# Relation weights in parts, a transpose six groups later, roots before gathers, and a branch moved ahead of a wait

## The chip, the core and the metric
The program runs on one core of a Trainium2 chip. The metric is the device time in microseconds of one execution of the whole program; lower is better. The core has five engines that run their own instruction queues in order and meet through semaphores: TensorE (PE, with its weight loads as PEld), VectorE (DVE), ScalarE (ACT), GpSimd (POOL) and SyncE (SP), which here only issues DMAs.

## The reference
A relational graph layer over 3,125 nodes and 53,125 edges sorted by destination, and then a mixture of experts in which one pair of experts serves all tokens.

```python
h = layernorm(x)                                    # LN1, 3125 x 256
transformed = einsum('ni,rio->rno', h, weight)      # 16 relations
out = segment_sum(transformed[rel_type, src] * norm, dst)
x = x + out
z = layernorm(x)                                    # LN2; a constant 8-expert router on mean(z)
y = einsum('ne,end->nd', w_dense, gelu(z @ W1 + b1) @ W2 + b2)
x = x + (layernorm(y + z) * gamma + beta)
```

All inputs are float32. The kernel needs float32 accuracy, so most products are split into high and low parts.

## The kernel before
The graph layer is computed the other way round: per node and relation the normalised rows of the sources are summed first, and the sums are multiplied by the relation's weights afterwards. Edges stand in 416 tiles of 128, and three tiles are a *group*, 139 groups in all. The nodes stand in 25 tiles of 128 (`x`, `xn`), which LN1 takes in six blocks (`XBLOCKS`).

**LN1.** DVE takes statistics and moments of a block, GpSimd `(var + eps) ** -0.5` (lines 470 and 471), DVE the biases, ScalarE writes `xn` (613), and SyncE stores it to `xn_d` in DRAM, from which all later gathers read. The first two groups (`RAW` = 2, six tiles) don't wait for that: they gather raw rows of `x` (463 with `x_in`), and DVE (864 to 881) and ScalarE (633, 643) normalise them. `RAW_BEHIND` says behind which block's roots on GpSimd each of those six gathers stands. Then GpSimd waits for `xn_stored` and gathers group after group; from group 4 on it waits until the `lo` parts of the group four before are there, since `gath` has room for four groups.

**A group.** ScalarE writes the `hi` part of each gathered tile, scaled by the edge's weight (656), DVE the `lo` part (995), DVE a one-hot selection `sel` (989), and TensorE sums edges into nodes with twelve products (1408) in PSUM. DVE adds the node that two groups share (1005, `carry`), and ScalarE copies the sums to a ring in SBUF (669, `evacuate`): that of group g - 1 ahead of group g's hi parts up to group 4, and that of group g - 2 behind them from group 6 on. TensorE waits for `evacuated` before it reuses PSUM two groups on.

**The transform.** Between the sums of groups TensorE multiplies finished node tiles by the relation weights `w` (1430), six *units* at most in a group; a unit is one relation and one half of the 256 inputs, 32 for a node tile. Group 3's six units are the first. `PLAN` fixes them ahead. Further behind, LN2 follows on DVE and ScalarE, and TensorE transposes its rows (`xl_tile`, 1439), which ScalarE keeps (`keep`, 679).

**Filler.** `keep_busy` (1445) issues products whose result isn't used: `WARMED` says how many before which group's sums, `WARMED_LAST` before the first transform. In the profile one float32 product of it counts as two.

**Other work on the queues.** The first experts' biases `b1` are transposed on TensorE behind group 2 (1460) and copied by ScalarE in group 3 (700). Both wait for `consts_in`, three small loads (382 to 384), which SyncE issues behind the sixteen loads of `w` (381). Behind the loop comes a branch (`general`) that falls through for this input; ScalarE, TensorE and the others each load `flag` and branch. Then the router runs with its exponential (741), and the two experts' products (1354 to 1356).

Of the kernel before, what the change touches and what calls it, by code (L numbers as in the profile page):

```python
# [13 lines left out]
P = 128  # L14
N_NODES, D = 3125, 256
N_RELS = 16
# [5 lines left out]
KH = D // P  # L22

OFF = P // 2
NT = -(-(N_NODES + OFF) // P)
# [53 lines left out]

RAW_BEHIND = (1, 2, 3) + (5,) * (GT * RAW - 3)  # L80

# [32 lines left out]
KEYS = P * N_RELS  # L114
NEWTON = 11
KEPT_BUSY = 8

WARMED = {0: 8, 1: 6, 2: 6, 3: 6, 4: 6}
WARMED_LAST = 6
# [5 lines left out]
def gnn_ffn(nc, x_in, src_in, dst_in, rel_in, norm_in, w_in, wr_in, br_in, w1_in, b1_in, w2_in, b2_in,  # L125
# [7 lines left out]
    with ctx:  # L133
# [14 lines left out]
        def sem(name):  # L148
            return ctx.enter_context(nc.semaphore(name))
# [141 lines left out]
        src_here, dst_here, rel_here, norm_here = sem("src_here"), sem("dst_here"), sem("rel_here"), sem("norm_here")  # L291
        consts_in, bc_in, w_here = sem("consts_in"), sem("bc_in"), sem("w_here")
        x_zeroed, rows_filled, ident_ready = sem("x_zeroed"), sem("rows_filled"), sem("ident_ready")
# [56 lines left out]
        def rows_of(t):  # L350
            return LAST if t == NT - 1 else P

        block = ctx.enter_context(nc.Block())

# [10 lines left out]
        def _(sp):  # L365
# [6 lines left out]
            sp.dma_start(x[0:full, NT - 1, :], x_in[N_NODES - LAST:N_NODES - LAST + full, :]).then_inc(x_in_sem[-1], 16)  # L372
            sp.dma_start(x[full:LAST, NT - 1, :], x_in[N_NODES - LAST + full:N_NODES, :]).then_inc(x_in_sem[-1], 16)
            for b, (t0, t1) in enumerate(XBLOCKS):
                sp.wait_ge(xn_ready, t1)
                if b == 0:
                    sp.dma_start(xn_d[0:P - OFF, :], xn[OFF:P, 0, :]).then_inc(xn_stored, 16)
                first = max(t0, 1)
                sp.dma_start(xn_tiles[:, first - 1:t1 - 1, :], xn[:, first:t1, :]).then_inc(xn_stored, 16)
            for r in range(N_RELS):  # L380
                sp.dma_start(w[:, r, :, :], w_in[r].rearrange("(h p) o -> p h o", p=P)).then_inc(w_here, 16)  # L381
            sp.dma_start(b1_rows[:], b1_in.rearrange("e (j p) -> (e j) p", p=P)).then_inc(consts_in, 16)
            sp.dma_start(wr[:], wr_in.rearrange("(h p) e -> p h e", p=P)).then_inc(consts_in, 16)
            sp.dma_start(br[:], br_in.unsqueeze(0)).then_inc(consts_in, 16)
            sp.dma_start(gamma[:], gamma_in.unsqueeze(0).to_broadcast([P, D])).then_inc(bc_in, 16)
            sp.dma_start(beta[:], beta_in.unsqueeze(0).to_broadcast([P, D])).then_inc(bc_in, 16)


# [196 lines left out]
        def _(act):  # L585
# [96 lines left out]
            for gr in range(NGR):  # L682
                if gr < RAW:
                    raw_root(gr)
                if gr == 1:

                    act.wait_ge(xn_stored, 16 * len(XBLOCKS) + 16)
                    raw_rows_all(1)
                    act.wait_ge(places_ready, 1)
                if 1 <= gr <= EARLY:  # L690
                    evacuate(gr - 1)
                split_hi(gr)
                for t in range(NT):
                    if gr == DONE_AT[t] + 3:
                        root(t)
                if gr > EARLY + 1:
                    evacuate(gr - 2)
                if gr == 3:
                    act.wait_ge(b1_tp, 1)
                    nc.scalar.activation(b1t[:], bank[6][:, 0:N_EXPERTS * NF], ACT.Copy).then_inc(b1t_ready, 1)  # L700
                for t in range(NT):
                    if gr == DONE_AT[t] + 6:
                        keep(t)
            evacuate(NGR - 2)
            evacuate(NGR - 1)
            for t in range(NT):
                if DONE_AT[t] + 3 >= NGR:
                    root(t)
                if t == NT - 1:
                    nc.scalar.activation(warm[:, 0:1], ident[0:1, 0:1], ACT.Exp)  # L710
                if DONE_AT[t] + 6 >= NGR:
                    keep(t)
# [3 lines left out]
            with act.If(general):  # L716
                with act.Fori(0, NT) as t:
# [17 lines left out]
                    for h in range(KH):  # L735
                        nc.scalar.activation(acc[:, h, bass.ds(t * P, P)], bank[1][:, h * P:(h + 1) * P], ACT.Copy,
                                             accum_out=mean_sum[:, h, bass.ds(t, 1)]).then_inc(fb_xlt, 1)


# [59 lines left out]
        def _(dve):  # L799
# [337 lines left out]
            with dve.If(general):  # L1137
# [36 lines left out]
                dve.wait_ge(part_ready, 2)  # L1174
                dve.wait_ge(last_sum, 2)

# [170 lines left out]
        def _(pe):  # L1347
# [65 lines left out]
            def transform(units):  # L1413
                for u in range(*units):
# [9 lines left out]
                    if t == 0 and k == 0:  # L1424
                        pe.wait_ge(w_here, 16 * N_RELS)
                        pe.wait_ge(ring_zeroed, 2)
                    r, h = divmod(k, KH)
                    col = t * P % RN
                    n = rows_of(t)
# [17 lines left out]
            for gr in range(NGR):  # L1447
# [7 lines left out]
                for t in range(NT):  # L1455
                    if gr == DONE_AT[t] + 4:
                        xl_tile(t)
                if gr == 2:
                    pe.wait_ge(consts_in, 48)
# [15 lines left out]
            general = pe.value_load(flag[0:1, 0:1], min_val=0, max_val=1)  # L1475
            pe.wait_ge(xl_ready, NT)
            sum_last()
            xl_tile(NT - 1)

            with pe.If(general):  # L1480
                pe.wait_ge(fb_const, 2)
                pe.wait_ge(xlt_ready, KH * NT + KH)
                with pe.Fori(0, NT) as t:
# [27 lines left out]
                pe.wait_ge(fb_kept, NT + 1)  # L1511
                sum_last()

# [73 lines left out]
```

## Time and profile before

| | us |
|---|---|
| median of 3 runs | 767.61 (766.94 to 768.32) |
| profiled execution | 769.64 |
| its span, first to last instruction | 767.8 |
| TensorE busy | 717.5 (93%) |
| GpSimd busy | 491.6 (64%) |
| DVE busy | 474.7 (62%) |
| ScalarE busy | 456.7 (59%) |
| mean granted clock of TensorE | 0.984 |

A busy TensorE isn't TensorE at its peak, since matrix products are pipelined, and the shares average stages with different limits. What counts is which wait ends last in a stage. Stages, by the trace: LN1 and the first gathers to 35 us, the group loop from there to 575, the rest of the last node tiles' transforms to 597, and the router and the experts to the end. "Landing" is the time from a DMA's issue to its semaphore.

### The profile page before, as it was taken

How to read it: one execution, taken by the hardware profiler on the slowest of the kernel's cores; microseconds unless marked ns; L12 is line 12 of the kernel's file. 1: busy time of each engine (PE TensorE's matmuls, PEld its weight loads, DVE VectorE, ACT ScalarE, POOL GpSimd, SP SyncE). 2: the span in 40 equal slices, each digit the busy share in tenths (PEclk: the TensorE clock that was granted, in tenths of full speed). 3: DMA queues.
4: the chain of work that ended last, by engine and by line, in shares of the span. 5: the costliest groups of instructions: out<-in, count | busy, mean ns of one | idle time of the engine just before them, and what ended most of it. 6: DMA issues, size and time to landing. Idle time of an engine off the chain costs nothing.

```text
span 767.8 us, 16174 instructions
## 1 busy us (share of the span) xinstructions
PE 717.5 (93%) x4677; PEld 667.0 (87%) x4677; DVE 474.7 (62%) x1233; ACT 456.7 (59%) x925; POOL 491.6 (64%) x517
## 2 busy tenths in 40 slices
PE   1679899999999999999999999999999889999993
PEld 1569799999998999989999998999998789999993
DVE  5754667775666665666665665566541587766763
ACT  4744775676667567667666766766750664553550
POOL 5667777777777777777777777777730172443441
PEclk9989999999999999999999999999999899999997
DMA  8963333333333333333333333333326200000001
GB/s 269 295 214 97 99 101 104 98 96 106 102 100 104 101 103 105 103 102 101 104 102 105 101 104 104 104 103 105 104 56 219 71 1 26 28 14 27 27 15 34
DMA packets 38913, 75.93 MB, mean 99 GB/s; under 512 B 8012, under 2 KB 23066, under 8 KB 38838
## 3 DMA queue, kind: packets, MB, share of 16 engines
q0 software_dynamic: 19968, 54.55, 24.8%
q1 hardware_dynamic: 18358, 19.60, 7.8%
q10 hardware_dynamic: 512, 0.85, 0.4%
q8 instruction: 38, 0.62, 0.3%
q14 instruction: 37, 0.30, 0.1%
HBM read 68.56 MB, written 6.41 MB: 98 GB/s over the span
## 4 chain that ended last, share of the span: by engine, by line
PE 56%; POOL 15%; issue 11%; DMA 7%; DVE 4%; ACT 3%; SPq 2%; ACTq 0%; POOLq 0%; DVEq 0%
PE ps L1430 25%; POOL gath L463 15%; PE ps L1408 13%; PE ps L1354 6%; PE ps L1355 6%; PE ps L1356 6%; DMA gath<-xn_d,idx_col 5%; SPq L381 1%; DVE lo L995 1%; DMA br<-in_L_ffn_br_dram 1%; DVE stat L820 1%; DMA x<-in_x_dram 1%; ACT hi L656 1%; ACT xn L613 1%; ACT ring L669 1%
## 5 line engine op out<-in xcount | busy, mean ns | idle before, releaser
L463 POOL DMA_INDIRECT gath<-xn_d,idx_col x410 | 406.7, 992 | 131.3 <-issue 112.7
L1430 PE MATMUL ps<-w,ring 128*128 128x256 f32 (+1 forms) x1600 | 372.5, 382 | 1.2 <-issue 1.1
L1430 PEld LDWEIGHTS ps<-w,ring 128*128 128x128 f32 (+1 forms) x1600 | 294.3, 191 | 37.5 <-issue 1.7
L656 ACT ACTIVATE hi<-gath,norm_col 128x256 fp32r<-128x256 f32 x416 | 193.9, 504 | 132.1 <-DMA gath<-xn_d,idx_col 71.6
L995 DVE SCALAR_TENSOR_TENSOR lo<-gath,norm_col,hi 128x256 fp32r<-128x256 f32 x416 | 186.8, 479 | 43.1 <-ACT hi L656 42.4
L1408 PE MATMUL ps<-sel,hi 128*128 128x176 f32 (+1 forms) x832 | 181.4, 300 | 4.1 <-ACT ring L669 3.2
L1408 PE MATMUL ps<-sel,lo 128*128 128x176 f32 (+1 forms) x832 | 161.5, 275 | 0.0
L669 ACT ACTIVATE ring<-ps 128x896 f32 (+1 forms) x139 | 129.4, 931 | 29.0 <-issue 14.0
L1408 PEld LDWEIGHTS ps<-sel,hi 128*128 128x128 f32 x832 | 135.7, 193 | 11.3 <-ACT ring L669 4.7
L1005 DVE TENSOR_TENSOR ps<-ps,ring 128x32 f32<-128x32 f32 x138 | 29.9, 217 | 162.1 <-PE ps L1408 95.4
L1408 PEld LDWEIGHTS ps<-sel,lo 128*128 128x128 f32 x832 | 127.3, 193 | 0.0
L989 DVE TENSOR_TENSOR sel<-iota,ps 128x576 fp32r<-128x576 f32 (+1 forms) x139 | 103.3, 743 | 0.6
L779 ACT ACTIVATE g<-ps,b1s 128x256 f32<-128x256 f32 (+1 forms) x104 | 42.5, 459 | 62.3 <-PE ps L1356 58.9
L1238 DVE TENSOR_TENSOR g_lo<-g,g_hi 128x512 fp32r<-128x512 f32 (+1 forms) x52 | 48.9, 964 | 24.7 <-ACT g_hi L785 24.7
L1354 PE MATMUL ps<-xs_hi,w_lo 128*128 128x256 f32 (+1 forms) x208 | 59.4, 286 | 1.9 <-DVE xs_lo L1186 1.0
L1355 PE MATMUL ps<-xs_lo,w_hi 128*128 128x256 f32 (+1 forms) x208 | 59.0, 284 | 0.0
L1356 PE MATMUL ps<-xs_hi,w_hi 128*128 128x256 f32 (+1 forms) x208 | 58.9, 283 | 0.0
L1354 PE MATMUL ps<-w_hi,g_lo 128*128 128x256 f32 x200 | 56.7, 284 | 1.1 <-DVE b2c L1283 1.1
L1355 PE MATMUL ps<-w_lo,g_hi 128*128 128x256 f32 x200 | 56.6, 283 | 0.0
L1356 PE MATMUL ps<-w_hi,g_hi 128*128 128x256 f32 x200 | 56.6, 283 | 0.0
L518 POOL TENSOR_TENSOR var_eps<-mv,eps 128x2 f32<-128x2 f32 (+1 forms) x14 | 2.7, 193 | 77.4 <-DVE mv L1257 69.3
L1354 PEld LDWEIGHTS ps<-xs_hi,w_lo 128*128 128x128 f32 x208 | 40.2, 193 | 2.6 <-issue 1.7
(185 smaller groups left out, 625.6 us busy)
## 6 DMA issues: line engine op xcount, KB each, us to landing
gath<-xn_d,idx_col POOLq DMA_INDIRECT x410, 2.8
w<-in_L_gnn_weight_dram SPq DMA_DIRECT2D x16, 256.0 KB, 6.5
w_all<-in_L_ffn_W_dram SPq DMA_DIRECT2D x8, 512.0 KB, 6.8
out_dram<-o SPq DMA_DIRECT2D x10, 256.0 KB, 2.1
x<-in_x_dram SPq DMA_DIRECT2D x2, 640.0 KB, 7.7
xn_d<-xn SPq DMA_DIRECT2D x2, 640.0 KB, 3.6
w_raw<-in_L_ffn_W_dram SPq DMA_DIRECT2D x2, 512.0 KB, 4.4
x<-in_x_dram SPq DMA_DIRECT2D x1, 768.0 KB, 7.9
```

Of the source, the lines that this page charges most:

```text
L463: nc.gpsimd.indirect_dma_start(out=gath[:, slot, :], out_offset=None, in_=table, in_offset=bass.IndirectOffsetOnAxis(ap=idx_flat[:, j:j + ...
L656: nc.scalar.activation(hi[:, j % (2 * GT), :], gath[:, j % (4 * GT), :], ACT.Copy, scale=norm_flat[:, j:j + 1]).then_inc(hi_ready, 1)
L669: nc.scalar.activation(agg[:, :, :, bass.ds(at0, n)], window, ACT.Copy).then_inc(evacuated, 1)
L779: last = nc.scalar.activation(g[:, u % 2, v, 0:m], bank[u][:, v * TG:v * TG + m], ACT.Gelu, bias=b1s[:, q:q + 1])
L989: V.tensor_tensor(sel[:, gr % 2, 0:n, :], iota[:].unsqueeze(1).to_broadcast([P, n, WK]), win_flat[:, GT * gr:GT * gr + n].unsqueeze(2).to_ ...
L995: V.scalar_tensor_tensor(out=lo[:, j % (2 * GT), :], in0=gath[:, j % (4 * GT), :], scalar=norm_flat[:, j:j + 1], in1=hi[:, j % (2 * GT), : ...
L1238: V.tensor_tensor(g_lo[:, b, 2 * u:2 * u + 2, 0:m], g[:, u % 2, :, 0:m], g_hi[:, b, 2 * u:2 * u + 2, 0:m].bitcast(F32), ALU.subtract).then ...
L1354: mm(out_ap, a_lo, b_hi, start=first, stop=False)
L1355: mm(out_ap, a_hi, b_lo, start=False, stop=False)
L1356: return mm(out_ap, a_hi, b_hi, start=False, stop=last)
L1408: done = mm(sums(gr)[:, h, cols], part[:, j % (2 * GT), h * P:(h + 1) * P], sel[:, gr % 2, i, 0:n], start=first and part is hi, stop=last ...
L1430: done = mm(bank[4 + t % 2][0:n, 0:D], agg[:, h, r, col:col + n], w[:, r, h, :], start=k == 0, stop=k == UNITS - 1)
```

## The change
Four things move. The relation weights are loaded in seven parts: four relations behind the stores of `xn`, then the five small loads, and then two relations at a time, each part behind the landing of the last gather of groups 0 to 5. TensorE waits for each part before the first unit that uses it. The biases' transpose moves from group 2 to group 9, and its copy on ScalarE from group 3 to group 10. `RAW_BEHIND` moves the six raw gathers one block back or more, to behind blocks 2, 3, 5, 5, 5 and 5. The six filler products before group 4 are left out. And the branch: TensorE takes it ahead of its wait for the last rows of LN2, and ScalarE ahead of its last copies.

```diff
-RAW_BEHIND = (1, 2, 3) + (5,) * (GT * RAW - 3)
+RAW_BEHIND = (2, 3) + (5,) * (GT * RAW - 2)
+W_EARLY, W_STEP = 4, 2
+W_PARTS = 1 + (N_RELS - W_EARLY) // W_STEP
-WARMED = {0: 8, 1: 6, 2: 6, 3: 6, 4: 6}
+WARMED = {0: 8, 1: 6, 2: 6, 3: 6}
...
+        def w_part(r):
+            return 0 if r < W_EARLY else 1 + (r - W_EARLY) // W_STEP
...
+            def load_weights(part):
+                for r in range(N_RELS):
+                    if w_part(r) == part:
+                        sp.dma_start(w[:, r, :, :], w_in[r].rearrange("(h p) o -> p h o", p=P)
+                                     ).then_inc(w_here[part], 16)
...
-            for r in range(N_RELS):
-                sp.dma_start(w[:, r, :, :], w_in[r].rearrange("(h p) o -> p h o", p=P)).then_inc(w_here, 16)
+            load_weights(0)
...
+            for part in range(1, W_PARTS):
+                j = GT * part - 1
+                sp.wait_ge(gathered[j % (4 * GT)], 16 * (j // (4 * GT)) + 16)
+                load_weights(part)
...
-                if gr == 3:
+                if gr == 10:
                     act.wait_ge(b1_tp, 1)
...
-                if DONE_AT[t] + 6 >= NGR:
+                if DONE_AT[t] + 6 >= NGR and t < NT - 1:
                     keep(t)
...
+            keep(NT - 1)
...
-                        pe.wait_ge(w_here, 16 * N_RELS)
                         pe.wait_ge(ring_zeroed, 2)
                     r, h = divmod(k, KH)
+                    if t == 0 and h == 0 and (r == 0 or w_part(r) > w_part(r - 1)):
+                        pe.wait_ge(w_here[w_part(r)], 16 * (W_EARLY if w_part(r) == 0 else W_STEP))
...
-                if gr == 2:
+                if gr == 9:
                     pe.wait_ge(consts_in, 48)
...
             pe.wait_ge(flag_ready, 1)
             general = pe.value_load(flag[0:1, 0:1], min_val=0, max_val=1)
-            pe.wait_ge(xl_ready, NT)
-            sum_last()
-            xl_tile(NT - 1)
-
             with pe.If(general):
...
+            pe.wait_ge(xl_ready, NT)
+            sum_last()
+            xl_tile(NT - 1)
```

**GpSimd in LN1.** Line 463 (480 in the changed kernel) is a gather, 470 and 471 (487, 488) a block's root. Before, behind block 1's root:

```order
L463 DMA gath<-in_x_dram,idx_col 128x256
L470 TENSOR_TENSOR ve_79<-mv_78,eps 128x6
L471 TENSOR_TENSOR rstd_80<-ve_79,minus_half 128x6
L463 DMA gath<-in_x_dram,idx_col 128x256
L470 TENSOR_TENSOR ve_79<-mv_78,eps 128x5
L471 TENSOR_TENSOR rstd_80<-ve_79,minus_half 128x5
L463 DMA gath<-in_x_dram,idx_col 128x256
L470 TENSOR_TENSOR ve_79<-mv_78,eps 128x4
L471 TENSOR_TENSOR rstd_80<-ve_79,minus_half 128x4
L470 TENSOR_TENSOR ve_79<-mv_78,eps 128x2
L471 TENSOR_TENSOR rstd_80<-ve_79,minus_half 128x2
L463 DMA gath<-in_x_dram,idx_col 128x256 x3
```

The changed kernel, behind the same root:

```order
L487 TENSOR_TENSOR ve_79<-mv_78,eps 128x6
L488 TENSOR_TENSOR rstd_80<-ve_79,minus_half 128x6
L480 DMA gath<-in_x_dram,idx_col 128x256
L487 TENSOR_TENSOR ve_79<-mv_78,eps 128x5
L488 TENSOR_TENSOR rstd_80<-ve_79,minus_half 128x5
L480 DMA gath<-in_x_dram,idx_col 128x256
L487 TENSOR_TENSOR ve_79<-mv_78,eps 128x4
L488 TENSOR_TENSOR rstd_80<-ve_79,minus_half 128x4
L487 TENSOR_TENSOR ve_79<-mv_78,eps 128x2
L488 TENSOR_TENSOR rstd_80<-ve_79,minus_half 128x2
L480 DMA gath<-in_x_dram,idx_col 128x256 x4
```

Each of the first three gathers has moved behind at least one more root; the third has passed two blocks, and four gathers now stand behind block 5.

**TensorE between groups 2 and 3.** The table's loads of group 3 (`place_t`), the biases' transpose (1460) and the filler (1445, 1464 in the changed kernel). Before:

```order
L1393 TENSOR_LOAD place_t
L1393 ISA x2
L1393 TENSOR_LOAD place_t
L1393 ISA x2
L1460 MATMUL ps<-ident,b_rows 128x32
L1445 MATMUL ps<-ones,ident 128x128 x6
```

The changed kernel:

```order
L1411 TENSOR_LOAD place_t
L1411 ISA x2
L1411 TENSOR_LOAD place_t
L1411 ISA x2
L1464 MATMUL ps<-ones,ident 128x128 x6
```

The transpose no longer stands between group 2's products and group 3's filler and products; it stands behind group 9's.

**TensorE between groups 3 and 4.** The filler of the first transform, the transform (1430, 1449) and group 4's first products (1408, 1426). Before:

```order
L1445 MATMUL ps<-ones,ident 128x128 x6
L1430 MATMUL ps<-w,ring 128x256 x6
L1445 MATMUL ps<-ones,ident 128x128 x6
L1408 MATMUL ps<-sel,hi 128x176 x2
```

The changed kernel:

```order
L1464 MATMUL ps<-ones,ident 128x128 x6
L1449 MATMUL ps<-w,ring 128x256 x6
L1426 MATMUL ps<-sel,hi 128x176 x2
```

The filler between the transform and group 4's products is gone.

**ScalarE behind the branch.** The end of the branch, the copies of the last rows (679, 696 in the changed kernel) and the router's exponential (741, 760). Before:

```order
L716 UNCONDITIONAL_BRANCH
L741 ACTIVATE rt<-ps,rt 1x8
L748 TENSOR_LOAD top_i
L748 ISA x2
```

The changed kernel:

```order
L733 UNCONDITIONAL_BRANCH
L696 ACTIVATE acc,mean_sum<-ps 128x128 x2
L760 ACTIVATE rt<-ps,rt 1x8
L767 TENSOR_LOAD top_i
```

The two copies of the last node tile, which stood ahead of the branch, now stand behind it.

## Rows read from the trace of the kernel before

**Rows 1.** The page, part 4: shares of the chain that ended last.
```profile
PE 56%; POOL 15%; issue 11%; DMA 7%; DVE 4%; ACT 3%; SPq 2%; ACTq 0%; POOLq 0%; DVEq 0%
```

**Rows 2.** Timeline, TensorE: start us, us, instruction [idle before <-releaser].
```profile
44.50 0.39 PE L1408 MATMUL ps<-sel,lo 128*128 128x192 f32 x2
48.11 0.31 PE L1460 MATMUL ps<-ident,b_rows 32*128 32x32 f32 x1 [3.22 <-DMA br<-in_L_ffn_br_dram]
48.35 2.93 PE L1445 MATMUL ps<-ones,ident 128*128 128x128 f32 x12
...
53.15 0.51 PE L1408 MATMUL ps<-sel,lo 128*128 128x192 f32 x2
...
57.84 1.50 PE L1445 MATMUL ps<-ones,ident 128*128 128x128 f32 x12
```

**Rows 3.** Timeline, the other engines, 42 to 58 us.
```profile
42.70 1.28 DVE L995 SCALAR_TENSOR_TENSOR lo<-gath,norm_col,hi 128x256 fp32r<-128x256 f32 x3 [1.47 <-ACT hi L656]
...
47.26 1.30 DVE L995 SCALAR_TENSOR_TENSOR lo<-gath,norm_col,hi 128x256 fp32r<-128x256 f32 x3 [1.47 <-ACT hi L656]
...
53.15 0.96 POOL L463 DMA_INDIRECT gath<-xn_d,idx_col  x1 [0.30 <-issue]
...
55.52 1.28 DVE L995 SCALAR_TENSOR_TENSOR lo<-gath,norm_col,hi 128x256 fp32r<-128x256 f32 x3 [1.49 <-ACT hi L656]
...
57.55 1.14 POOL L463 DMA_INDIRECT gath<-xn_d,idx_col  x1 [3.45 <-DVE lo L995]
```

**Rows 4.** Stretches: window, us, busy us (count) by engine, granted clock, DMA, GB/s.
```profile
45.00:48.00 3.00, 0.00 (x0) 0.00 (x0) 1.53 (x5) 2.09 (x4) 2.19 (x3) 0.76 1.03 321
80.00:84.00 4.00, 1.79 (x14) 1.45 (x13) 3.08 (x13) 3.02 (x6) 3.09 (x4) 1.00 0.37 102
84.00:88.00 4.00, 3.94 (x10) 3.22 (x11) 3.05 (x8) 2.25 (x5) 3.08 (x4) 0.57 0.31 94
```

**Rows 5.** Timeline, GpSimd in LN1 and the first gathers.
```profile
14.16 1.20 POOL L463 DMA_INDIRECT gath<-in_x_dram,idx_col  x1 [2.05 <-ACT idx_col L618]
...
15.68 1.36 POOL L471 TENSOR_TENSOR rstd<-ve,minus_half 128x6 f32<-128x6 f32 x1
...
20.20 1.03 POOL L463 DMA_INDIRECT gath<-in_x_dram,idx_col  x1 [0.19 <-issue]
...
23.71 1.43 POOL L463 DMA_INDIRECT gath<-in_x_dram,idx_col  x1 [0.18 <-issue]
...
31.17 0.95 POOL L463 DMA_INDIRECT gath<-xn_d,idx_col  x1 [3.51 <-DMA xn_d<-xn]
```

**Rows 6.** Line 463, gathers issued before 31 us, then from 31 to 50.
```profile
DMA to landing us min/median/max: 4.0/4.2/4.4
...
DMA to landing us min/median/max: 3.6/6.1/6.7
```

**Rows 7.** Timeline, ScalarE and DVE in LN1.
```profile
23.84 3.04 ACT L613 ACTIVATE xn<-x,nb,rstd 128x256 f32<-128x256 f32 x6
...
24.58 1.08 DVE L864 BATCH_NORM_STATS2 raw_stat<-gath 128x6 f32<-128x256 f32 x3
...
29.73 0.29 DVE L910 TENSOR_SCALAR behind<-first_row,ring_ends 128x139 f32<-128x139 f32 x1
```

**Rows 8.** Line 463, gathers from 57 to 466 us.
```profile
L463 POOL DMA_INDIRECT gath<-xn_d,idx_col x315: 952/957/1972, 57.6 to 465.8; - x158
...
DMA to landing us min/median/max: 2.7/2.8/5.0
```

**Rows 9.** Timeline near group 112, ScalarE and TensorE.
```profile
470.87 0.51 ACT L656 ACTIVATE hi<-gath,norm_col 128x256 fp32r<-128x256 f32 x1 [2.95 <-DMA gath<-xn_d,idx_col]
...
472.57 0.46 PE L1408 MATMUL ps<-sel,hi 128*128 128x176 f32 x2 [0.55 <-ACT ring L669]
```

**Rows 10.** Timeline, ScalarE before the exponential of the router.
```profile
601.81 0.26 ACT L741 ACTIVATE rt<-ps,rt 1x8 f32<-1x8 f32 x1 [0.42 <-issue]
```

**Rows 11.** Stretches, gathers of line 463 alone: busy us (count), clock, DMA.
```profile
161.00:215.00 54.00, 41.70 (x41) 1.00 0.36 101
...
463.00:565.00 102.00, 77.69 (x80) 1.00 0.36 103
```

More of the change, by code:

```diff
@@ L291, in gnn_ffn @@
         src_here, dst_here, rel_here, norm_here = sem("src_here"), sem("dst_here"), sem("rel_here"), sem("norm_here")
-        consts_in, bc_in, w_here = sem("consts_in"), sem("bc_in"), sem("w_here")
+        consts_in, bc_in = sem("consts_in"), sem("bc_in")
+        w_here = [sem(f"w_here{p}") for p in range(W_PARTS)]
         x_zeroed, rows_filled, ident_ready = sem("x_zeroed"), sem("rows_filled"), sem("ident_ready")
@@ L1174, in _ @@
                 dve.wait_ge(part_ready, 2)
-                dve.wait_ge(last_sum, 2)
             n_route = [0]
@@ L1475, in _ @@
             general = pe.value_load(flag[0:1, 0:1], min_val=0, max_val=1)
-            pe.wait_ge(xl_ready, NT)
-            sum_last()
-            xl_tile(NT - 1)
             with pe.If(general):
                 pe.wait_ge(fb_const, 2)
-                pe.wait_ge(xlt_ready, KH * NT + KH)
+                pe.wait_ge(xlt_ready, KH * NT)
                 with pe.Fori(0, NT) as t:
@@ L1511, in _ @@
                 pe.wait_ge(fb_kept, NT + 1)
-                sum_last()
+                pe.wait_ge(fb_xlt, KH * NT + KH)
+            pe.wait_ge(xl_ready, NT)
+            sum_last()
+            xl_tile(NT - 1)
             pe.wait_ge(wr_ready, 1)
```

## The prediction

> **What bounds the kernel now.** I read the page's chain first, then timelines of the first 60 us, then one late stretch in which the chain passes through a gather. The chain runs 56% through TensorE, but also 15% through the issue of gathers on GpSimd and 5% through their landing [rows 1]. So two engines pace the group loop in turn. GpSimd takes three gathers a group, a median 0.957 us each and about 0.30 us between two. From 57.55 to 465.8 us stand 315 of them, 1.300 us each, and none waits longer than that 0.3 [rows 3, 8]. TensorE enters this stretch ahead of the gathers and is caught by them at its end: at 470.87 ScalarE has idled 2.95 us for the gather issued at 465.8, the evacuation behind it in its queue comes late, and TensorE's products of group 112 follow at 472.57, after an idle 0.55 us [rows 9]. Behind that point the chain is TensorE alone. So the reader is to see that GpSimd sets the start of group 112: what counts at the end is how much earlier it starts to gather for group 8, not how much TensorE gains.
>
> **The biases' transpose and the weights.** TensorE ends group 2's products at 44.50 + 0.39 = 44.89 and then stands before the biases' transpose until 48.11, 3.22 us, for constants queued behind 4 MB of relation weights [rows 2]. Behind that wait are group 3's twelve warm-up products and its sums. In the idle time the granted clock falls, to a mean of 0.76 in 45 to 48 us [rows 4], between the levels of 2.4 and 1.2 GHz, and the twelve take 2.93 us instead of the 1.50 of group 4's [rows 2]. Group 3's sums end at 53.15 + 0.51 = 53.66.
>
> The change takes the transpose on to group 9. What is late next is group 3's split, whose lo parts end at 47.26 + 1.30 = 48.56 [rows 3]. Group 2's ended at 42.70 + 1.28 = 43.98, its products 0.91 us later [rows 2, 3]. The same 0.91 puts group 3's end at 49.47, **4.19 us earlier**. Behind it is one chain: carry, evacuation, hi parts, group 4's lo parts (55.52 + 1.28 = 56.80), and the gather of group 8, which waited 3.45 us for them until 57.55 [rows 3]. That would be 53.36. GpSimd's own row of gathers was done at 53.15 + 0.96 = 54.11 [rows 3]; it follows only if it has moved too. The earlier LN1, below, gives it that.
>
> The relation weights in parts: the first six units want three relations and four are loaded ahead; of the six later parts of 512 KB each is wanted at least one group after its trigger, the last three groups after. I cost them at zero; what hides them is the products of those groups. If that cover were gone TensorE would wait for a load, but its lead over GpSimd, below, would take it. Gathers of 31 to 50 us landed after a median of 6.1 us, with the weights in flight, where 2.8 is the later median [rows 6, 8]; ScalarE came to them only later, so less crowding is worth nothing by itself.
>
> **Group 4's warm-up is dropped**: twelve products, 1.50 us on TensorE [rows 2]. They stand behind the transform, and group 8's gather doesn't wait for them. TensorE leads by so much more; since GpSimd sets group 112 this is worth 0 at the end. The clock did fall in this kernel after thin work: 0.57 in 84 to 88 us, right after 4 us with 1.79 us of products [rows 4]. If it falls because of the missing filler, TensorE pays from the same lead, at worst the slow half of six units and a group's sums, some 4 us at half clock.
>
> The Trainium skill (TensorE: Matmul & The Clock Gate, HAM oscillation) says to leave no long idle gaps, since TensorE then restarts at the low clock; that speaks against taking filler out. By that rule the drop would cost TensorE up to those 4 us, and the sum the same less the lead. The trace agrees that the clock falls after thin work, and shows none in group 4, where the filler still was.
>
> **The early gathers behind the roots.** In LN1 GpSimd takes roots and gathers in one row. The pow of block 2 starts at 15.68, behind the gather of 14.16 [rows 5]; its input has been there for about 2 us. With that gather behind it, it ends at about 15.1, block 3's at 18.0, block 5's at 21.6, where it was done at 23.5, 0.18 before the gather of 23.71. ScalarE's last xn tile ended at 23.84 + 3.04 = 26.88 [rows 7]; less the 1.2 us by which block 2 came late, 25.5. The gathers from xn_d, first at 31.17 [rows 5], wait for the store of that tile: 29.8. GpSimd's row of gathers would end at 52.8, and with its waits for lo parts of groups 2 and 3 on the way it is free when group 4's are there. The condition above holds.
>
> The price is group 0's third gather: issued at 20.20 before [rows 5], now behind block 5's root, at 21.9. Early gathers landed after 4.0 to 4.4 us, a median of 4.2 [rows 6]: at 26.1, and its statistics end 0.4 later, at 26.5, where they ended at 24.58 + 1.08 = 25.66 [rows 7]. All behind them on DVE is queued, up to the wrap flags at 29.73, and TensorE's first sums wait for those [rows 7]. I take **0.9 us** late, from the median. Bounds: 0.6 by a landing of 4.0, and 1.4 if the four gathers, now one behind another, land in 4.8; the 6.1 of the crowded time is an outer end. GpSimd's group 8 moves 4.19 - 0.9 = **3.3 us** earlier.
>
> **From group 8 to group 112.** The gather of 465.8 took 5.0 us to land where the median is 2.8 [rows 8, 9]. Whether such a late one falls on a group that needs it is chance. Of the 2.2 us TensorE visibly idled 0.55, and the rest was its lead and its own queue. With the same late landing the gain is GpSimd's 3.3; without it, up to 2.2 more. I take **0.8** more, nearer the idle row. So 4.1 at the loop's end, bounds 2.8 and 5.8.
>
> **The branch in a wait.** After its last copies, in which it had waited for TensorE, ScalarE reads the flag and branches, 0.42 us before the exponential at 601.81 [rows 10]. Now it does so before that wait, while TensorE works. The logits are there first, so the whole **0.4** is on the path. TensorE's own branch goes into its wait for xl and adds nothing. Bounds 0 and 0.6.
>
> **Sum:** 3.3 + 0.8 + 0.4 = 4.5 us. The profiled execution took 769.64 (span 767.8), which gives 765.1; it stands 2.0 over the median of 767.61, so **763.1**.
>
> **Rivals.**
> 1. *The front eats half.* Group 0 is 1.4 late, and the clock still falls in group 3, whose warm-up has 1 us of idle time on either side; 0.91 becomes about 2.1. For it: 1.79 us of products in 4 were followed by a fall [rows 4]. Against: group 3 has 3 us in 4. The gain is 4.2 - 1.4 - 1.2 + 0.4, and 0 to 0.8 for the landing: 764.8 to 765.6.
> 2. *No late landing where it hurts, and gathers issued faster.* Those of 463 to 565 us took 77.69/80 = 0.971 us [rows 11], those before 1.300 - 0.302 = 0.998. TensorE's lead is smaller from the start, so more of the loop runs as the end does. A hundred gathers at 0.02 less give 2, and the landing 1 more than I took: gain 7.5, 760.1.
> 3. *Slower: the gathers' issue stretches.* A gather takes 0.952 us at best and up to 1.972 [rows 8]; in 161 to 215 us the mean is 41.70/41 = 1.017 [rows 11]. The change shifts the gathers against DVE's work. If all 315 ran at 1.017 in place of 0.998, they would take 6.0 us more: 769.1. It decides from 4.5/315 = 0.014 us a gather on. Against it: that is the worst stretch, and in the last one it is 0.971. The Trainium skill (SBUF — State Buffer, Who interferes with whom) states that a VectorE instruction with two SBUF inputs contends with a GpSimd instruction that reads SBUF, and the lo split has two. By that rule the gathers under a lo split lengthen; the trace agrees only in that some take longer, while the median stays near the minimum.
> 4. *It doesn't do what it says*: TensorE gets its 4 us and GpSimd none, because another wait holds group 8 near 57.5. No row but lo's speaks for one. Gain 0.4, and 0 to 0.8: 766.4 to 767.2.
>
> **How the numbers follow.** Forecast (762 to 764.7): 0.58. Rival 1: 0.16. Rival 2: 0.13. Rival 4: 0.07. Rival 3: 0.06, half of it beyond 769.1. The range, 760.4 to 766.0, leaves out rivals 3 and 4 and part of rival 2. A measurement of this kernel can tell 0.2%, 1.5 us, from no change, so faster means below 766.1: the forecast and rivals 1 and 2, 0.87, and some of rival 4 make 0.89; same 0.08; slower 0.03.
>
> **What would show it.** Right: no DMA wait of TensorE at 45 to 48 us and a clock of 1.00 through group 3; group 3's sums end near 50.4; the first gather from xn_d near 29.8 and group 8's near 54.3; the flag's 0.42 us gone before the exponential; group 112 still waits for a gather, or nearly. Wrong: group 8's gather moves by less than 2.5 or more than 4.5 us; TensorE's gain at group 12 survives beyond group 112, larger than GpSimd's shift by over 1.5, which would mean that I mistook who sets group 112; the mean gather leaves 0.98 to 1.01 us.

## The result and the profile after

The changed kernel took 764.14 us (median of 6 runs, 762.50 to 765.39) beside 768.18 for the kernel before on the same chip: a ratio of 0.9951, 95% interval 0.9938 to 0.9964, so about 3.8 us or 0.5% faster. Twelve later runs gave 763.18 beside 767.52, a ratio of 0.9945 [0.9928, 0.9962]. The forecast was 763.1, in a range of 760.4 to 766.0. The profiled execution took 765.39 us (span 763.6), where that of before took 769.64 (767.8).

The chain of the changed kernel hardly passes through the gathers any more, to compare with [rows 1]:

```profile
PE 89%; DVE 3%; issue 2%; ACT 2%; DMA 1%; POOL 1%; ACTq 0%; POOLq 0%; DVEq 0%
```

**The front, TensorE.** The same stretch as [rows 2], the timeline of TensorE:

```profile
45.54 0.39 PE L1426 MATMUL ps<-sel,lo 128*128 128x192 f32 x2
46.66 1.60 PE L1464 MATMUL ps<-ones,ident 128*128 128x128 f32 x12 [0.74 <-issue]
...
50.09 0.39 PE L1426 MATMUL ps<-sel,lo 128*128 128x192 f32 x2
51.23 2.82 PE L1464 MATMUL ps<-ones,ident 128*128 128x128 f32 x12 [0.75 <-issue]
53.84 3.22 PE L1449 MATMUL ps<-w,ring 128*128 128x256 f32 x12
56.71 0.54 PE L1426 MATMUL ps<-sel,hi 128*128 128x176 f32 x2
```

The wait for a DMA is gone, and group 3's sums end at 50.48 instead of 53.66. But the clock, which had fallen in group 3, now falls a group later, and the filler of the first transform takes 2.82 us. The windows against those of [rows 4]:

```profile
45.00:48.00 3.00, 2.26 (x21) 2.10 (x19) 1.66 (x4) 1.05 (x2) 2.34 (x3) 1.00 0.93 297
51.00:55.00 4.00, 3.77 (x16) 3.57 (x17) 2.51 (x7) 3.32 (x7) 2.27 (x4) 0.57 0.66 207
80.00:84.00 4.00, 3.63 (x17) 3.11 (x18) 3.86 (x12) 3.94 (x8) 3.08 (x4) 0.76 0.35 102
```

**The front, the other engines.** GpSimd in LN1 and then, as in [rows 5]:

```profile
15.03 1.52 POOL L480 DMA_INDIRECT gath<-in_x_dram,idx_col  x1 [0.19 <-issue]
...
21.79 1.04 POOL L480 DMA_INDIRECT gath<-in_x_dram,idx_col  x1 [0.17 <-issue]
...
30.06 0.95 POOL L480 DMA_INDIRECT gath<-xn_d,idx_col  x1 [3.48 <-DMA xn_d<-xn]
...
54.90 1.13 POOL L480 DMA_INDIRECT gath<-xn_d,idx_col  x1 [1.12 <-DVE lo L1014]
```

DVE, where [rows 7] stood, and then behind group 3's split:

```profile
26.05 0.43 DVE L883 BATCH_NORM_STATS2 raw_stat<-gath 128x6 f32<-128x256 f32 x1 [1.86 <-DMA gath<-in_x_dram,idx_col]
...
30.45 0.29 DVE L929 TENSOR_SCALAR behind<-first_row,ring_ends 128x139 f32<-128x139 f32 x1
...
49.74 0.91 DVE L1107 MEMSET ring<- 128x1024 f32 x1 [0.16 <-issue]
50.57 0.69 DVE L1008 TENSOR_TENSOR sel<-iota,ps 128x576 fp32r<-128x576 f32 x1
51.18 0.20 DVE L1024 TENSOR_TENSOR ps<-ps,ring 128x32 f32<-128x32 f32 x1
```

ScalarE waits for that last row, the carry of group 3, before it evacuates:

```profile
51.51 0.95 ACT L686 ACTIVATE ring<-ps 128x896 f32 x1 [2.45 <-DVE ps L1024]
```

So the gather of group 8 comes at 54.90 instead of 57.55, 2.65 us earlier. It still waits for the lo parts, 1.12 us instead of 3.45.

**The loop.** The row that answers to [rows 8]:

```profile
L480 POOL DMA_INDIRECT gath<-xn_d,idx_col x316: 945/949/1970, 57.6 to 465.4; - x158
...
DMA to landing us min/median/max: 2.7/2.8/4.1
```

The shortest and the median gather are some 8 ns shorter than before (952/957 there), and the latest landing of this stretch is 4.1 us after its issue, not 5.0. Group 112's first gather is issued at 459.05 (before: 463.24), and TensorE starts the last group at 568.88 (before: 573.48): 4.60 us.

**The end.** ScalarE goes from its last copy straight into the exponential, without the idle 0.42 of [rows 10]; its first GELU is the second row:

```profile
596.26 0.26 ACT L760 ACTIVATE rt<-ps,rt 1x8 f32<-1x8 f32 x1
...
603.47 0.81 ACT L798 ACTIVATE g<-ps,b1s 128x256 f32<-128x256 f32 x2
```

Before, the first GELU stood here:

```profile
608.59 0.81 ACT L779 ACTIVATE g<-ps,b1s 128x256 f32<-128x256 f32 x2
```

The last group starts 4.60 us earlier than before, the exponential 5.55 (before: 601.81), the first GELU 5.12, and the span ends 4.25 earlier.

### The profile page after: what moved, and what is told of

Read it like the earlier page. It is cut to its first block, busy times and chain, and to the rows that moved or that the text cites. A ratio compares the mean times of both kernels' runs of the same rounds, so it can differ in the third digit from the quotient of the medians.

```text
span 763.6 us, 16150 instructions
## 1 busy us (share of the span) xinstructions
PE 713.8 (93%) x4665; PEld 664.1 (87%) x4665; DVE 476.3 (62%) x1233; ACT 457.9 (60%) x925; POOL 488.6 (64%) x517
## 4 chain that ended last, share of the span: by engine, by line
PE 89%; DVE 3%; issue 2%; ACT 2%; DMA 1%; POOL 1%; ACTq 0%; POOLq 0%; DVEq 0%
PE ps L1449 46%; PE ps L1426 24%; PE ps L1372 6%; PE ps L1374 6%; PE ps L1373 6%; PE ps L1464 1%; DMA src_rows<-in_src_dram 1%; PE ps L1458 1%; POOL rstd L488 1%; DMA gath<-in_x_dram,idx_col 1%; DVE g_lo L1256 1%; ACT g L798 0%; POOL gath L480 0%; DVE lo L1014 0%; ACT hi L673 0%
```

## The experiments

All compare with the kernel before on the same chip. e12 is an edit of the kernel before, e10 the changed kernel unaltered, and all others are edits of the changed kernel. Because one profile shows one execution, I list for each profile four numbers: TensorE's start of group 12, GpSimd's first gather of group 112, TensorE's way from group 12 to group 138, and what is left from there to the end.

```
kernel                     ratio   95% interval     g12    P112   g12-138  rest
before                       -           -         88.25  463.24  485.23  194.4
changed                   0.9951  0.9938-0.9964    86.12  459.05  482.76  194.7
changed again             0.9945  0.9928-0.9962    83.76  458.22  483.51  193.6
e1  transpose back        0.9957  0.9940-0.9974    86.50  457.49  481.46  193.6
e2  weights at once       0.9953  0.9938-0.9968    84.46  455.46  481.45  193.6
e9  both back             0.9958  0.9938-0.9979    84.10  457.20  482.71  194.7
e12 transpose alone       0.9974  0.9954-0.9995    83.52  459.76  486.28  194.7
e3  early gathers back    0.9963  0.9950-0.9977    83.57  458.45  484.09  193.6
e4  branch back           0.9952  0.9938-0.9967    84.28  457.19  482.69  194.3
e5  filler back           0.9950  0.9928-0.9972    87.24  457.58  481.46  194.1
e6  TensorE later         0.9957  0.9942-0.9971    84.47  455.48  481.47  194.1
e7  gathers later         0.9948  0.9933-0.9962    84.43  456.98  481.99  194.1
e8  zeroing in idle time  0.9919  0.9892-0.9946    84.30  456.77  482.03  193.9
e11 e8 and e2             0.9933  0.9908-0.9957    84.30  456.42  482.51  194.0
```

Four profiles (e1, e2, e5, e6) share 481.45 to 481.47 us from group 12 to 138: that is TensorE with nothing late. What stands above it was lost at a few groups. With e2's starts of the groups as the measure, this is where (us from one group's start to the next, over e2's, first in all and then by group; groups under 0.12 are left out):

```
before         3.78   50: 0.45  51: 0.45  76: 0.92  77: 0.45  108: 0.16  111: 0.80  112: 0.54
changed        1.31   85: 0.20  91: 0.20  107: 0.32  108: 0.54
changed again  2.06   50: 0.47  51: 0.45  82: 0.36  91: 0.34  119: 0.26
e9             1.26   85: 0.21  91: 0.30  102: 0.31  108: 0.15  125: 0.27
e3             2.62   50: 0.36  51: 0.45  68: 0.14  81: 0.46  82: 0.35  91: 0.28  119: 0.38
e12            4.84   33: 0.52  34: 0.53  50: 0.69  51: 0.45  76: 1.02  77: 0.45  108: 0.49  124: 0.13  125: 0.54
e7             0.53   91: 0.31
e4             1.24   82: 0.35  91: 0.42  99: 0.27
e8             0.58   108: 0.53
e11            1.06   98: 0.52  99: 0.44
```

A hit costs TensorE 0.2 to 1.5 us, mostly spread over two groups, and only part of it shows as idle time.

**Each remedy of the wait undone alone.**

```diff
-                if gr == 9:
+                if gr == 2:
                     pe.wait_ge(consts_in, 48)
```

(and ScalarE's copy at group 3 again)

> The changed kernel with one part undone: the biases' transpose stands behind group 2 again, its copy in group 3. The constants are now queued behind four relations, not sixteen. Theory A (either of the two moves alone removes the wait of 3.22 us): TensorE shows no DMA wait before the transpose, since group 2 ends at 45.9 us and the constants should land near 38; the time is within 0.5 us of the changed kernel (764.1). Theory B (the transpose's place is what counts): TensorE waits 2 to 3 us again, the clock falls from 46 us, and the time goes back to 766 to 768.

Measured 762.99 us beside 766.23, ratio 0.9957. No DMA holds TensorE up before the transpose in e1:

```profile
47.01 0.24 PE L1479 MATMUL ps<-ident,b_rows 32*128 32x32 f32 x1 [0.73 <-issue]
```

```diff
-            load_weights(0)
+            for part in range(W_PARTS):
+                load_weights(part)
```

(and no parts behind the gathers)

> The changed kernel with all sixteen relations loaded in one row behind the stores, ahead of the five small loads, as before; the transpose stays in group 9. Theory A: no wait of TensorE for the constants, since they are wanted 25 us later; gathers of 31 to 50 us land after 6 us instead of 4 to 7, and nothing waits for them; time within 0.5 us of 764.1. Theory B (less crowding of the DMA queues is worth something): group 8's gather starts later than 54.90 us by 0.5 or more, and the time is 765 or more.

Measured 762.41, ratio 0.9953. Neither alone costs anything that can be told: for this wait the weights in parts and the later transpose are each enough.

**Both undone together, and the transpose alone.** The first is e1's and e2's edits in one.

> The changed kernel with both of its remedies for TensorE's wait undone: the biases' transpose at group 2 again, and all relation weights loaded at once ahead of the constants. The warm-up, the early gathers and the branch stay as changed. Theory A (the DMA wait at 45 to 48 us was what cost the time): the wait of about 3 us is back, group 3's sums end near 53 us, GpSimd's gather for group 8 is near 57, and of the gain of about 4 us at most 1 is left: a ratio of 0.9985 to 1.000. Theory B (most of the gain is the later gathers' pace and landings, with other causes than the wait): the wait is back too, but the gain stays over 2 us, a ratio below 0.9975.

Measured 763.85 beside 767.52, ratio 0.9958. Both theories expected the wait of about 3 us back. It is not, or hardly; TensorE in e9:

```profile
44.47 0.39 PE L1423 MATMUL ps<-sel,lo 128*128 128x192 f32 x2
45.73 0.24 PE L1476 MATMUL ps<-ident,b_rows 32*128 32x32 f32 x1 [0.87 <-DMA br<-in_L_ffn_br_dram]
45.90 1.60 PE L1461 MATMUL ps<-ones,ident 128*128 128x128 f32 x12
```

The ratio is the one of theory B, but the premise of both failed. The wait is 0.87 us where the kernel before waited 3.22, with the same transpose in the same place and all 4 MB ahead of its constants. SyncE's queue of e9 began the weights at 26.04:

```profile
26.04 9.71 SPq L385 DMA_DIRECT2D w<-in_L_gnn_weight_dram  x16
```

Before, and in e12, whose LN1 is the kernel before's (its edit follows), they began here:

```profile
27.31 10.27 SPq L381 DMA_DIRECT2D w<-in_L_gnn_weight_dram  x16
```

```profile
26.23 10.39 SPq L381 DMA_DIRECT2D w<-in_L_gnn_weight_dram  x16
```

The start alone doesn't tell, since TensorE's sums shift with the execution too. What decides is how far the first load of weights stands ahead of the end of group 0's sums. In the three profiles with the old order of early gathers (before, e3, e12) it is 9.7 to 9.9 us, in all eleven with the new one 11.1 to 12.3. So the new order, which stores LN1's last tile earlier and starts the sums later, gives the loads 1.2 to 2.7 us more: it is a third remedy for the same wait. And what is left of the wait costs nothing in e9: from group 0's sums to group 3's it takes 12.25 us, as in e12 and e10 without any wait (12.26, 12.26), where the kernel before took 16.46. How the new order does by itself, in the kernel before, was not run.

```diff
-                if gr == 2:
+                if gr == 9:
                     pe.wait_ge(consts_in, 48)
```

(the only edit, with ScalarE's copy from group 3 to 10, in the kernel before)

> The kernel before, with one edit alone: the biases' transpose and its copy six and seven groups later (groups 9 and 10). Theory A: the wait at 45 us goes, group 3's sums end near 49.5, the gather for group 8 is bound by GpSimd's own row, at about 54 to 55, and nearly the whole gain is there: a ratio of 0.9945 to 0.9965. Theory B: under 2 us, a ratio above 0.9975. The rival that GpSimd's row of LN1 has to move as well for the gain to last gives something between, some 2.5 us, 0.9967.

Measured 765.69 beside 767.52, ratio 0.9974 [0.9954, 0.9995]: about 2 us, half of the whole. That lies between the two theories, nearest to the rival named last. Its front is the best of all: group 3's sums end at 48.31, and TensorE starts group 12 at 83.52, 4.7 us before the old time. Yet it loses 4.8 us on the way to group 138. ScalarE and TensorE of e12 at group 77:

```profile
332.11 0.51 ACT L656 ACTIVATE hi<-gath,norm_col 128x256 fp32r<-128x256 f32 x1 [2.94 <-DMA gath<-xn_d,idx_col]
```

```profile
333.81 0.46 PE L1408 MATMUL ps<-sel,hi 128*128 128x176 f32 x2 [0.67 <-ACT ring L669]
```

This is the pattern of [rows 9] once more, and the table above has four more places of loss, where less of it or none shows as idle time. Its loop ends 3.7 us earlier than the old one, and its first gather of group 112 stands 3.5 earlier: GpSimd holding back the rest fits this profile. The other edits together are worth the rest: on the same chip e12's median is 2.5 us above the changed kernel's (765.69 against 763.18). Which of them brings it is less clear. e3, below, has the same order of early gathers and group 8's gather at the same time (54.98, e12 55.01), and gained 0.37% all the same.

**Early gathers before the roots again.**

```diff
-RAW_BEHIND = (2, 3) + (5,) * (GT * RAW - 2)
+RAW_BEHIND = (1, 2, 3) + (5,) * (GT * RAW - 3)
```

> The changed kernel with the six raw gathers behind blocks 1, 2, 3, 5, 5, 5 again. Group 0's sums ended 1.04 us later in the changed kernel (38.24 against 37.20). Theory A (the late third gather delays the chain that sets group 8's gather): the sums of group 0 end near 37.2, group 3's near 49.4, and group 8's gather starts at 54.4, bounded by GpSimd's own row, 0.5 us earlier than 54.90; the time is 0 to 1 us lower than the changed kernel's. Theory B (the earlier roots are worth their 1.1 us): the gathers from xn_d start at 31.2 and the time is 0.5 to 1.1 us higher.

Measured 763.16 beside 766.23, ratio 0.9963. TensorE is earlier in the front (group 0's sums end at 36.46, in the three others on its chip at 37.24 to 38.59), GpSimd's first gather from xn_d is later (31.90), and it loses 2.6 us in the loop. In the time the two nearly cancel: e3's median is 0.2 to 0.8 us above those of the same three. The rows of the gathers from 57 to 466 us (ns: min/median/max) show something unforeseen. e3:

```profile
L480 POOL DMA_INDIRECT gath<-xn_d,idx_col x316: 952/957/1970, 57.5 to 464.7; - x158
```

e9, with the new order:

```profile
L477 POOL DMA_INDIRECT gath<-xn_d,idx_col x316: 942/946/1977, 57.8 to 464.8; - x158
```

e12, with the old:

```profile
L463 POOL DMA_INDIRECT gath<-xn_d,idx_col x315: 953/960/1300, 57.5 to 464.8; - x158
```

All three profiles with the old order of early gathers (before, e3, e12) have a shortest gather of 952 or 953 ns and a median of 957 to 960. All eleven with the new order have 941 to 945 and 946 to 949. e3 differs from the changed kernel in this table alone, so the order brings it; how, no run here tells. It isn't shown to be worth much. At 10 ns each, the 312 gathers from group 8 to 112 would take 3 us less, but a few dozen long ones count as well: added up, the 312 took 308.4 to 310.6 us with the old order and 306.4 to 309.1 with the new. e3's 308.4 is less than the changed kernel's 309.1.

**The branch back ahead of the last rows' copies.**

```diff
-            keep(NT - 1)
...
+            pe.wait_ge(xl_ready, NT)
+            sum_last()
+            xl_tile(NT - 1)
```

(as in the kernel before, on both engines)

> The changed kernel with the branches of TensorE and ScalarE where they were: ScalarE behind its last copies, TensorE behind the last transposes. Theory A: 0.4 us of idle time is back before the exponential, and the time is 0.4 us higher. Theory B (the products behind it run at the low clock either way, and what the branch gives is lost there): the first GELU stands as far behind the last transform as in the changed kernel, within 0.2 us, and the time is unchanged.

Measured 762.69, ratio 0.9952, beside 0.9951: no difference, though the interval is too wide to rule out the 0.4 us that were expected. From group 138 on it takes 194.3 us, the changed kernel 193.6 and 194.7 in two executions. The 0.42 us of idle time is back before e4's exponential.

**The filler of group 4 back.**

```diff
-WARMED = {0: 8, 1: 6, 2: 6, 3: 6}
+WARMED = {0: 8, 1: 6, 2: 6, 3: 6, 4: 6}
```

> The changed kernel with the six filler products before group 4's sums again, 1.50 us on TensorE. Theory A (GpSimd's gathers set the loop's end, TensorE has lead): TensorE is 1.5 us later at group 12 and less than 0.5 us later at group 112; time within 0.5 us of 764.1. Theory B (TensorE paces the loop throughout): 1.3 to 1.5 us higher.

Measured 763.29 beside 766.90, ratio 0.9950: no difference in the medians. In the profile TensorE starts group 12 later than in any other variant (87.24), also because the clock fell at 52.0 us. From there on e5 loses nothing, as e2 does, and its loop ends 2.79 us after e2's, which is its lag of 2.78 at group 12. So where no gather is late, TensorE's place at group 12 counts in full. Against the kernel before e5 gains 1.0 us at group 12 and 4.8 at the loop's end, since the 3.78 us of losses are gone.

**TensorE held back, and GpSimd held back.** First eight filler products (sixteen in the profile) ahead of group 5:

```diff
-WARMED = {0: 8, 1: 6, 2: 6, 3: 6}
+WARMED = {0: 8, 1: 6, 2: 6, 3: 6, 5: 8}
```

> The changed kernel with eight filler products (2.0 us) before group 5's sums. Theory A: TensorE is 2.0 later at group 12, its waits for gathers near groups 91 and 108 vanish (1.1 us in the changed kernel), so about 0.9 us is left at the loop's end: 765.0. Theory B: 2.0 us higher, 766.1.

Measured 764.02, ratio 0.9957. The filler took its time,

```profile
57.98 1.95 PE L1464 MATMUL ps<-ones,ident 128*128 128x128 f32 x16
```

but group 12 starts at 84.47, as in e2 (84.46). The delay had not been absorbed by then: groups 8 and 11 still start 1.5 us later than e2's (71.37 against 69.85, and 78.92 against 77.41). It vanishes between groups 11 and 12, which takes 5.55 us in e6 and 7.05 in e2, where the granted clock fell earlier. The windows of e2 and then of e6:

```profile
76.00:80.00 4.00, 2.59 (x12) 2.60 (x13) 3.07 (x12) 3.00 (x6) 3.12 (x3) 0.65 0.37 102
80.00:84.00 4.00, 4.00 (x12) 3.19 (x12) 2.40 (x6) 2.11 (x4) 3.02 (x3) 0.50 0.33 98
```

```profile
76.00:80.00 4.00, 2.01 (x18) 1.84 (x17) 3.06 (x11) 3.21 (x9) 3.08 (x4) 0.98 0.35 101
80.00:84.00 4.00, 4.00 (x14) 3.47 (x14) 3.69 (x11) 2.98 (x6) 3.10 (x3) 0.59 0.32 98
```

In all fourteen profiles this stretch takes 5.5 to 7.1 us. So e6 delivered no delay to the loop in this execution, and its profile tells nothing of what a delay would cost there. Then five clears of 128 x 256 on GpSimd ahead of group 8's gathers:

```diff
+                if gr == 8:
+                    for _ in range(5):
+                        after(nc.gpsimd.memset(acc[:, :, NT * P:ACOLS], 0.0))
                 for j in tiles_of(gr):
                     gather(j, xn_d)
```

> The changed kernel with five memsets on GpSimd (about 2.2 us with their waits) before group 8's gathers. Theory A: every gather behind is 2.2 us later, TensorE waits for gathers from group 51 on, and the loop's end is 1.5 to 2.2 us later: 765.6 to 766.3. Theory B (TensorE paces): TensorE's lead takes it, at most 0.5 us higher.

Measured 762.80, ratio 0.9948. The timeline of GpSimd in e7:

```profile
53.30 1.79 POOL L505 MEMSET acc<- 128x256 f32 x5 [0.50 <-DVE lo L1017]
55.37 0.95 POOL L480 DMA_INDIRECT gath<-xn_d,idx_col  x1 [0.28 <-POOL acc L505]
```

The gather is 1.3 us later than e2's (54.03), and that of group 112 1.5 later. TensorE loses 0.5 us in the loop, less than the 1.3 and 2.1 of the changed kernel's two executions. So the gathers can start about this much later without a loss that stands out from one execution to the next.

**The ring's zeroing in DVE's idle time.** DVE clears the ring's two halves (0.91 us each) in groups 2 and 3, between a group's split and its carry, on the way to group 8's gather. Here it does so behind the carry of the group before, ahead of the split:

```diff
                 if 1 < gr <= EARLY:
                     carry(gr - 1)
+                if gr in (2, 3):
+                    dve.wait_ge(xn_stored, 16 * len(XBLOCKS) + 16)
+                    V.memset(agg[:, gr - 2, :, 0:OFF], 0.0).then_inc(ring_zeroed, 1)
...
-                if gr in (2, 3):
-                    dve.wait_ge(xn_stored, 16 * len(XBLOCKS) + 16)
-                    V.memset(agg[:, gr - 2, :, 0:OFF], 0.0).then_inc(ring_zeroed, 1)
```

> The changed kernel with DVE's two memsets of the ring (0.91 us each) ahead of the lo parts of groups 2 and 3, where DVE idles 1.47 us for ScalarE, instead of behind them. Theory A (they stand on the chain from one group's sums to the next's): the carries of groups 2 and 3 come 0.5 us earlier each, group 8's gather starts at about 53.9 instead of 54.90, TensorE's clock may not fall behind group 3; time 0.5 to 1.5 us lower, 763. Theory B: the chain doesn't pass there, no difference.

Measured 760.65 (4 runs) beside 766.90, ratio 0.9919 [0.9892, 0.9946]. The carry now waits for the products and not behind the clearing; DVE in e8:

```profile
49.94 0.75 DVE L1008 TENSOR_TENSOR sel<-iota,ps 128x576 fp32r<-128x576 f32 x1
51.12 0.21 DVE L1024 TENSOR_TENSOR ps<-ps,ring 128x32 f32<-128x32 f32 x1 [0.44 <-PE ps L1425]
```

From group 0's sums to group 8's gather it takes 54.87 - 39.21 = 15.66 us; the changed kernel took 16.66 and 16.68, and e11, with the same edit, 15.86. That 0.8 to 1.0 us is shown; whether the kernel is faster by 2 is not, as the next run says.

> Two experiments in one: the ring's second part is zeroed behind the carry, in DVE's idle time, and all weights are loaded at once. If the gains of the two stand beside one another, it is below the 0.9919 of the first. If what the first gained was chance of where late landings fell, it comes out at 0.993 to 0.995, like all the other variants.

Measured 762.60 beside 767.52, ratio 0.9933 [0.9908, 0.9957] (7 runs): above 0.9919, and within what the changed kernel shows on the same chip (0.9945; its median is 0.6 us higher, with an interval of -0.2 to 1.5). The two edits together don't come out below e8's 0.9919. Both versions with the zeroing moved are the fastest on their chips, and stay a hint.

**The changed kernel once more.**

> The changed kernel once more, unaltered, beside the others on one chip. Both theories: a ratio of 0.995 within its interval. Its profile tells how much of the places in the front (group 0's sums between 37 and 39 us, whether the clock falls at group 3 or 4 or only after 76 us) belongs to the kernel and how much to one execution: if the clock's fall at 51 us is the kernel's own, it is there again.

Ratio 0.9945. TensorE's timeline of this execution:

```profile
50.06 0.39 PE L1426 MATMUL ps<-sel,lo 128*128 128x192 f32 x2
51.12 1.60 PE L1464 MATMUL ps<-ones,ident 128*128 128x128 f32 x12 [0.67 <-issue]
52.55 2.78 PE L1449 MATMUL ps<-w,ring 128*128 128x256 f32 x12
54.98 0.54 PE L1426 MATMUL ps<-sel,hi 128*128 128x176 f32 x2
```

Group 3 ends within 0.03 us of the first execution, and the same filler takes 1.60 instead of 2.82: the fall of the clock at 51 us belongs to one execution and not to the kernel. It made TensorE 1.7 us later at group 4, and still at group 11. At group 12 it is 2.4, since the second fall of the clock also cost the first execution 0.6 more. Most of that lasted: group 138 starts 1.6 us earlier here, with 0.75 more lost in the loop.

## Why the prediction came out, and where it didn't

The sum of 4.5 us met 3.8 to 4.3 measured. Its terms did not all hold, and that it came so near is in part luck: group 8's gather moved less than forecast, and the loop after it gave more.

**The wait goes.** Held: no DMA wait, and group 3's sums end at 50.48 (forecast 50.4). The price of the early gathers came near too: the flags at 30.45 instead of 29.73, group 0's sums 1.04 us later, forecast 0.9. The first gather from `xn_d` came at 30.06, forecast 29.8. Single profiles scatter by more than these differences, but over all of them (three with the old order, eleven with the new) the means say the same: group 0's sums end 1.3 us later and the gathers from `xn_d` start 1.3 earlier. That the new order would by itself shorten the wait was not seen: it had a price in the sum, and a gain only for GpSimd's row.

**Group 8's gather 3.3 us earlier.** Mis-sized: 2.65. The chain behind the sums was taken over from the profile before, where carry, evacuation and split took 3.14 us from the sums' end to the lo parts. After, they took 3.67. With TensorE earlier, DVE's clearing of the ring (49.74, 0.91 us) and a selection (0.69) stand between split and carry, and the carry waits behind them. Before, these two were done in the time that TensorE waited. It is the cover that I had to name and didn't. e8 moves both clears away and gets 1.0 us back, about half of it in group 3.

**A clock of 1.00 through group 3, and a fall at worst on TensorE's lead.** The clock held through group 3, then stood at its lower level (1.2 GHz, not 2.4) from 51.4 to 54.8 us. The Trainium skill (TensorE: Matmul & The Clock Gate, HAM oscillation) warns of long idle gaps. The gaps here were short: with 0.66 to 0.75 us in either execution, the clock of the same kernel fell in one and not in the other, and in e5, with the filler back, it fell at 52.0 all the same. So dropping the filler isn't shown to be what cost it. That TensorE would pay for a fall from its lead, at no cost at the end, did not hold: between the two executions of the changed kernel 1.6 of the 2.4 us at group 12 are still there at the loop's end.

**Only GpSimd counts, up to group 112.** Half right. In e12's profile 4.7 us of gain at group 12 become 3.7 at the loop's end, with stalls for gathers on the way. But without late gathers TensorE's place counts in full (e5 against e2), and in the changed kernel the 4.60 us at the loop's end are exactly 2.13 from TensorE's start of group 12 and 2.47 from losses that are gone. So both engines set the end, TensorE by its start and GpSimd by what it makes TensorE lose. And the front is only part of what moves the gathers. I carried 3.3 us over unchanged and left the 1.300 us from gather to gather as it was. In the changed kernel it is 1.295, and 1.287 to 1.293 in ten of the others. Of the 4.19 us at group 112, 2.65 came from the front and 1.54 from the pace. The 0.8 for the landing thus had company that I hadn't named; my second rival, faster gathers, was in part what happened, though by 5 to 13 ns a gather and not 20. How much of that pace comes with the new order of the early gathers stays open, since e3, with the old order, has 1.293. The third rival, slower gathers, did not come: no kernel has a longer pace than before.

**Group 112 still waits, or nearly.** It doesn't: in the changed kernel the loss there is gone, as it is at 50 and 76, and 0.86 us are left at 107 and 108. I had read one stall, that of group 112, where there were three, of 0.9, 1.4 and 1.3 us; with the gathers earlier against TensorE, late landings cost it 0 to 2.1 us in the profiles with the new order, where the three were 3.78 before.

**The branch, 0.4 us.** The idle time before the exponential went, as forecast. From the last group to the first GELU the changed kernel gained 0.52 us (5.12 against 4.60), and behind it it lost 0.87. That loss isn't the edit's, since the same kernel in its second execution took 159.0 us from the first GELU to the end, the first 160.1, and the kernel before 159.25; the clock was at half from 600.9 to 604.3 us in the first. With a spread of 1.1 us in the kernel itself, neither these profiles nor e4's 0.9952 can tell 0.4 us from nothing. The term is neither shown nor refuted.

**Which edit does it?** The fourth rival, that GpSimd gets nothing of TensorE's gain, did not come (group 8's gather moved by 2.65 us). The later transpose alone gives about 2 us (e12), and the rest needs others beside it. In the changed kernel each of the five edits could be undone without a clear loss in 8 to 10 runs; the largest is that of the early gathers, and its interval (0.9950 to 0.9977) overlaps the others'. Even the two that aim at the wait are together dispensable (e9), since the early gathers' new place shortens the same wait to 0.87 us, and nothing is late by that. What remains open is what that new place gives alone, how the other 2 us divide, and why a gather is 10 ns shorter.

## What to carry to other kernels

When one wait goes, redo the whole chain behind it from the engines' queues: work that had been done under the wait stands on the path next. Where two engines pace a loop in turn, take the time apart as one engine's start, its undisturbed way, and what the other makes it lose, and measure all three before crediting a gain. Undo the parts singly and together before keeping them all: remedies for the same wait look like several gains, and are one.

## What the runs showed of the hardware

- A gather (128 rows by indirect DMA) took GpSimd 952 or 953 ns at best in three profiles and 941 to 945 in eleven, by the place of the first gathers in its queue hundreds of microseconds before; the gap between two stayed at 0.305 us in all.
- A gather in the loop usually landed 2.8 us after its issue; single ones took 4.0 to 5.0, and where one met a group that needed it, ScalarE stood 2.9 us and TensorE idled 0.6 or 0.7 and lost up to 1.5.
- The same kernel's clock fell at 51 us in one execution and not in the next. Between groups 11 and 12 the clock was at half for part of the way in every profile, and the way took 5.5 to 7.1 us.
- Steps that are the same in two kernels stood up to 1.2 us apart (group 0's sums, before and e12), and up to 2.2 among the eleven profiles with the new order. Differences of a microsecond between two single profiles of the front say nothing by themselves.
